# Linear attention of a decoder: keys and queries by four batches, norms by products

**Profiler page.** How to read it: one execution, slowest core, us unless ns; L and a number is a source line. 1 busy time by engine, 2 the same in 40 slices (tenths; PEclk the granted TensorE clock), 3 DMA queues, 4 the chain that set the end, 5 groups by cost and what they waited for, 6 DMA issues and landing times. The chain is left out here.

```text
span 1997.7 us, 34568 instructions
## 1 busy us (share of the span) xinstructions
PE 1489.2 (75%) x13107; PEld 1077.9 (54%) x13107; DVE 1240.3 (62%) x2882; ACT 774.2 (39%) x1704; POOL 421.0 (21%) x481
## 2 busy tenths in 40 slices
PE   4895416869989799998699988999999798300016
PEld 2563414436655677776688875566666466200014
DVE  2796574669958555555566655644433488787663
ACT  2782002437642455554355653522222287100003
POOL 1540002444200124444223220000000232100021
PEclk9898556979989899999799998999999999655558
DMA  2000000000010100000300000000000000121100
GB/s 80 2 3 3 0 8 21 1 33 2 2 63 1 43 1 2 1 2 1 127 2 2 1 2 19 1 1 1 1 1 1 23 3 3 49 37 32 34 8 21
DMA packets 29634, 31.83 MB, mean 16 GB/s; under 512 B 5456, under 2 KB 24865, under 8 KB 28833
## 3 DMA queue, kind: packets, MB, share of 16 engines
q1 hardware_dynamic: 29473, 29.66, 5.3%
HBM read 25.45 MB, written 4.19 MB: 15 GB/s over the span
## 5 line engine op out<-in xcount | busy, mean ns | idle before, releaser
L1788 DVE TENSOR_TENSOR sub_hid<-sub_act_g,psum 128x512 f32<-128x512 f32 x160 | 109.6, 686 | 172.3 <-ACT sub_act_g L1763 171.4
L1763 ACT ACTIVATE sub_act_g<-psum 128x512 f32<-128x512 f32 x160 | 95.1, 597 | 294.3 <-PE psum L1723 294.2
L1733 PEld LDWEIGHTS psum<-sub_experts_d,sub_hid 128*128 128x128 f32 x1280 | 165.5, 191 | 76.5 <-issue 61.7
L1733 PE MATMUL psum<-sub_experts_d,sub_hid 128*128 128x128 f32 x1280 | 170.6, 277 | 6.5 <-DVE sub_hid L1788 6.3
L1722 PE MATMUL psum<-all_XT,sub_experts_g 128*128 128x512 f32 x320 | 168.1, 607 | 2.0 <-DVE sub_hid L1788 2.0
L1723 PE MATMUL psum<-all_XT,sub_experts_u 128*128 128x512 f32 x320 | 165.8, 600 | 0.0
L253 POOL TENSOR_SCALAR all_X<-all_X,sub_norm_st 128x128 f32<-128x128 f32 x44 | 37.1, 853 | 599.9 <-DVE sub_norm_st L237 587.4
L2357 PE MATMUL psum<-all_ident,sub_count 16*128 16x16 f32 x1 | 0.3, 285 | 208.8 <-DVEq L2438 208.8
L281 ACT ACTIVATE sub_norm_st<-sub_norm_st,all_eps 128x16 f32<-128x16 f32 x11 | 3.4, 308 | 302.9 <-DVE sub_norm_st L235 302.9
L473 PE MATMUL psum<-all_ident,sub_P 128*128 128x128 f32 x768 | 108.3, 286 | 7.2 <-ACT sub_PT L584 3.6
L2357 PEld LDWEIGHTS psum<-all_ident,sub_count 16*128 16x128 f32 x1 | 0.2, 178 | 209.6 <-DVEq L2438 209.6
(11 more groups left out here) (481 smaller groups left out, 3584.3 us busy)
## 6 DMA issues: line engine op xcount, KB each, us to landing
sub_experts_g<-in_f_g SPq DMA_DIRECT2D x1, 2048.0 KB
sub_experts_u<-in_f_u SPq DMA_DIRECT2D x1, 2048.0 KB
sub_experts_d<-in_f_d SPq DMA_DIRECT2D x1, 2048.0 KB
dist_scratch<-sub_dist SPq DMA_DIRECT2D x4, 256.0 KB, 2.9
sub_dist_rows<-dist_scratch SPq DMA_DIRECT2D x8, 128.0 KB, 3.4
costs_scratch<-sub_cost_rows SPq DMA_DIRECT2D x8, 128.0 KB, 3.0
sub_here<-costs_scratch SPq DMA_DIRECT2D x8, 128.0 KB, 3.9
sub_gates<-gate_scratch SPq DMA_DIRECT2D x8, 128.0 KB, 2.7
```

The source lines that it names most:

```text
L1733: last = mm(m.PS[:, 4 + e % 2, j * 128:(j + 1) * 128], hid[:, e % 2, c, j * 128:(j + 1) * 128], wd[:, chunks * e + c, :], start=(c == 0), ...
L1763: act.activation(act_g[:, n % 2, :], m.PS[:, 2 * (n % 2), :], ACT.Silu).then_inc(silued.sem, 1)
L1788: dve.tensor_tensor(hid[:, e % 2, u % chunks, :], act_g[:, n % 2, :], m.PS[:, 2 * (n % 2) + 1, :], ALU.mult).then_inc(freed.sem, 1)
```

**Old kernel.**

| what | value |
|---|---|
| median of 3 runs | 2016.52 us (2006.29 to 2016.55) |
| profiled execution: its own time | 1999.46 us |
| profiled execution: span | 1997.7 us |
| TensorE busy | 1489.2 us (75% of the span) |
| VectorE busy | 1240.3 us (62%) |
| ScalarE busy | 774.2 us (39%) |
| GpSimd busy | 421.0 us (21%) |
| mean granted TensorE clock | 0.872 |

**Computes.**

```python
def _L0_xattn_ref(query, key, value, key_padding_mask, Wq, bq, Wk, bk, Wv, bv, Wo, bo):
    ...
    q = query @ Wq.T + bq
    k = key @ Wk.T + bk
    v = value @ Wv.T + bv
    q = 1.0 + jax.nn.elu(q)
    k = 1.0 + jax.nn.elu(k)
    k = jnp.where(key_padding_mask[:, :, None], 0.0, k)
    q = q.reshape(b, n, h, dh).transpose(0, 2, 1, 3)
    k = k.reshape(b, n, h, dh).transpose(0, 2, 1, 3)
    v = v.reshape(b, n, h, dh).transpose(0, 2, 1, 3)
    q = _l2_normalize(q, axis=2)
    k = _l2_normalize(k, axis=3)
    kv = jnp.einsum('bhnd,bhne->bhde', k, v)
    out = jnp.einsum('bhnd,bhde->bhne', q, kv)
    out = out.transpose(0, 2, 1, 3).reshape(b, n, d)
    return out @ Wo.T + bo
```

**Patch.** Keys are now made by channels like queries, four batches to one product; their bias goes into ScalarE's exponential and into one VectorE instruction that takes the product out of PSUM (max of z + 1 and of min(exp z, 1)). ScalarE squares; a product of the keys' squares with the head mask gives the norms by rows, and accumulation gives the queries' norms by channels. The product that transposes keys back to rows is scaled by the norm and the mask as it leaves PSUM. The output weights are multiplied into the masked sums of each batch before the queries, and the queries' norm is applied in the copy between. The output bias is added to `X` by GpSimd. All is one block, unrolled in four groups of four batches, the back part in the order 0, 1, 3, 2.

```diff
--- before.py
+++ after.py
@@ -939,21 +939,53 @@
 def linear_attention(m, A):
     nc = m.nc
+    G = 4
+    GROUPS = NB // G
+    LATE = (0, 1, 3, 2)
     with ExitStack() as ctx:
         def sb(name, shape, dt=F32):
             return m.sb(ctx, name, shape, dt)
         wq, wkv, wo = sb("w_q", [128, 128]), sb("w_kv", [128, 256]), sb("w_o", [128, D])
-        bq, bkv, bo = sb("b_q", [128, 1]), sb("b_kv", [128, 256]), sb("b_o", [128, D])
+        bcol, bv, bo = sb("b_col", [128, 2]), sb("b_v", [128, 128]), sb("b_o", [128, D])
         block_mask, mask8 = sb("block_mask", [128, 128]), sb("mask8", [128, NB], U8)
-        yield ([(wq[:], A["x0_q"]), (wkv[:], A["x0_kv"]), (wo[:], A["x0_o"]), (bq[:], A["x0_bq"]),
-                     (bkv[:], A["x0_bkv"].partition_broadcast(128)), (bo[:], A["x0_bo"].partition_broadcast(128)),
-                     (block_mask[:], A["c_block"]), (mask8[:], A["mask_k"])])
+        yield ([(wq[:], A["x0_q"]), (wkv[:], A["x0_kv"]), (wo[:], A["x0_o"]), (bcol[:, 0:1], A["x0_bq"]),
+                (bcol[:, 1:2], A["x0_bkv"][0:128].unsqueeze(1)), (bv[:], A["x0_bkv"][128:256].partition_broadcast(128)),
+                (bo[:], A["x0_bo"].partition_broadcast(128)), (block_mask[:], A["c_block"]), (mask8[:], A["mask_k"])])
+        bcol1, keep = sb("b_col1", [128, 2]), sb("keep", [128, NB])
         Q, K, V = (sb(n, [128, NB, 128]) for n in ("Q", "K", "V"))
-
-        projected, stored = m.named("projected", NB), m.named("stored", NB)
-        opening = Opening(m, ctx, (1, 2, 3, 5))
+        eq, ek = sb("exp_q", [128, NB, 128]), sb("exp_k", [128, NB, 128])
+        square = sb("square", [128, NB, 128])
+        unit, mixed, gain = (sb(n, [128, NB, 128]) for n in ("unit", "mixed", "gain"))
+        ssq, roots, shares = sb("ssq", [128, NB]), sb("roots", [128, NB * NH + NB]), sb("shares", [128, NB * NH + NB])
+        k_made, k_exp, k_taken, k_squared = (m.named(n, GROUPS) for n in ("projected", "elu_exp", "stored", "sq_ready"))
+        q_made, q_exp, q_taken = (m.named(n, GROUPS) for n in ("q_made", "exped", "q_ready"))
+        v_made, v_taken, k_turned, k_unit = (m.named(n, GROUPS) for n in ("v_made", "v_ready", "probs_turned", "qk_unit"))
+        kv_made, kv_masked, mix_made, mix_scaled = (m.named(n, GROUPS) for n in ("kv_made", "kv_masked", "o_made", "o_moved"))
+        y_ready = m.named("y_ready", GROUPS)
+        summed, rooted, q_share, biased = (m.named(n) for n in ("norm_sums", "norm_roots", "elu_low", "added"))
+        opening = Opening(m, ctx, (4, 5, 6, 7))
+        def four(t, g):
+            return t[:, G * g:G * g + G, :]
+        def flat(t, g):
+            return four(t, g).rearrange("p a c -> p (a c)")
+        def block4(bank):
+            return m.PS[:, bank, :].rearrange("p (a c) -> p a c", a=G)
+        def by_head(t, g):
+            return t[:, G * NH * g:G * NH * g + G * NH].unsqueeze(2).to_broadcast([128, G * NH, 8])
         with nc.Block() as block:
             @block.sync
             def _(sp):
@@ -962,127 +994,171 @@
             @block.gpsimd
             def _(pool):
                 opening.gpsimd(pool)
+                opening.ready(pool, GROUPS - 1)
+                pool.tensor_tensor(m.X[:], m.X[:], bo[:].unsqueeze(1).to_broadcast([128, NB, D]), ALU.add).then_inc(biased.sem, 1)
+            @block.tensor
+            def _(pe):
+                mm = nc.tensor.matmul
+                def keys(g):
+                    mm(m.PS[:, g, :], wkv[:, 0:128], flat(m.CT, g), start=True, stop=True).then_inc(k_made.sem, 1)
+                def queries(g):
+                    opening.ready(pe, g)
+                    mm(m.PS[:, 4 + g, :], wq[:], flat(m.XT, g), start=True, stop=True).then_inc(q_made.sem, 1)
+                def values(g):
+                    pe.wait_ge(k_taken.sem, k_taken.at(0, g))
+                    for j in range(G):
+                        last = mm(m.PS[:, g, j * 128:(j + 1) * 128], m.CT[:, G * g + j, :], wkv[:, 128:256], start=True, stop=True)
+                    last.then_inc(v_made.sem, 1)
+                def sums(g):
+                    if g == 0:
+                        pe.wait_ge(q_taken.sem, q_taken.at(0, 2))
+                    pe.wait_ge(k_squared.sem, k_squared.at(0, g))
+                    for b in range(G * g, G * g + G):
+                        last = mm(m.PS[:, 6, NH * b:NH * b + NH], square[:, b, :], m.headmask[:], start=True, stop=True)
+                    if g == GROUPS - 1:
+                        last.then_inc(summed.sem, 1)
+                def turn_keys(g):
+                    if g == 2:
+                        pe.wait_ge(rooted.sem, rooted.at(0))
+                    else:
+                        pe.wait_ge(q_taken.sem, q_taken.at(0, g))
+                    for j in range(G):
+                        last = nc.tensor.transpose(m.PS[:, 4 + g, j * 128:(j + 1) * 128], K[:, G * g + j, :], m.ident[:])
+                    last.then_inc(k_turned.sem, 1)
+                def products(g):
+                    pe.wait_ge(k_unit.sem, k_unit.at(0, LATE.index(g)))
+                    pe.wait_ge(v_taken.sem, v_taken.at(0, g))
+                    for j in range(G):
+                        last = mm(m.PS[:, 4 + g, j * 128:(j + 1) * 128], V[:, G * g + j, :], unit[:, G * g + j, :],
+                                  start=True, stop=True)
+                    last.then_inc(kv_made.sem, 1)
+                def mix(g):
+                    pe.wait_ge(kv_masked.sem, kv_masked.at(0, LATE.index(g)))
+                    for j in range(G):
+                        last = mm(m.PS[:, g, j * 128:(j + 1) * 128], mixed[:, G * g + j, :], wo[:], start=True, stop=True)
+                    last.then_inc(mix_made.sem, 1)
+                def output(g):
+                    pe.wait_ge(mix_scaled.sem, mix_scaled.at(0, LATE.index(g)))
+                    for j in range(G):
+                        last = mm(m.PS[:, 4 + g, j * 128:(j + 1) * 128], Q[:, G * g + j, :], gain[:, G * g + j, :],
+                                  start=True, stop=True)
+                    last.then_inc(y_ready.sem, 1)
+                opening.loaded(pe)
+                for g in range(GROUPS):
+                    keys(g)
+                opening.turn(pe, range(GROUPS))
+                for g in range(GROUPS):
+                    queries(g)
+                for g in range(GROUPS):
+                    values(g)
+                for g in range(GROUPS):
+                    sums(g)
+                for g in LATE:
+                    turn_keys(g)
+                for i in range(GROUPS + 2):
+                    if i < GROUPS:
+                        products(LATE[i])
+                    if 1 <= i < GROUPS + 1:
+                        mix(LATE[i - 1])
+                    if i >= 2:
+                        output(LATE[i - 2])
             @block.scalar
             def _(act):
                 opening.scalar(act)
                 act.preload_act_table(ACT.Exp)
-                opening.move(act, range(4))
-
-            @block.tensor
-            def _(pe):
-                opening.turn(pe, range(4))
-                for b in range(NB):
-                    ps = m.PS[:, 4 * (b % 2), :]
-                    opening.ready(pe, b // 4)
-                    if b >= 2:
-                        pe.wait_ge(stored.sem, stored.at(0, b - 2))
-                    nc.tensor.matmul(ps[:, 0:128], wq[:], m.XT[:, b, :], start=True, stop=True)
-                    nc.tensor.matmul(ps[:, 128:384], m.CT[:, b, :], wkv[:], start=True, stop=True).then_inc(projected.sem, 1)
+                opening.loaded(act)
+                for g in range(GROUPS):
+                    act.wait_ge(k_made.sem, k_made.at(0, g))
+                    act.activation(flat(ek, g), m.PS[:, g, :], ACT.Exp, bias=bcol[:, 1:2]).then_inc(k_exp.sem, 1)
+                opening.move(act, range(GROUPS))
+                for g in range(GROUPS):
+                    act.wait_ge(q_made.sem, q_made.at(0, g))
+                    act.activation(flat(eq, g), m.PS[:, 4 + g, :], ACT.Exp, bias=bcol[:, 0:1]).then_inc(q_exp.sem, 1)
+                act.preload_act_table(ACT.Sqrt)
+                for g in range(GROUPS):
+                    act.wait_ge(k_taken.sem, k_taken.at(0, g))
+                    act.activation(flat(square, g), flat(K, g), ACT.Square).then_inc(k_squared.sem, 1)
+                for g in range(GROUPS):
+                    act.wait_ge(q_taken.sem, q_taken.at(0, g))
+                    for b in range(G * g, G * g + G):
+                        last = act.activation(eq[:, b, :], Q[:, b, :], ACT.Square, accum_out=ssq[:, b:b + 1])
+                act.drain()
+                act.activation(roots[:, NB * NH:], ssq[:], ACT.Sqrt)
+                act.wait_ge(summed.sem, summed.at(0))
+                act.activation(roots[:, 0:NB * NH], m.PS[:, 6, 0:NB * NH], ACT.Sqrt).then_inc(rooted.sem, 1)
+                act.wait_ge(q_share.sem, q_share.at(0))
+                for g in LATE:
```

(140 more changed lines are left out.)

**Outcome.** Change in run time: -2.7%.

| what | before | after |
|---|---|---|
| median | 2012.93 us (2006.29 to 2016.55, 4 runs) | 1958.47 us (1956.59 to 1961.05, 4 runs) |
| profiled execution: its time / its span | 1999.46 / 1997.7 us | 1961.05 / 1959.3 us |
| the linear attention alone, first instruction to first of the next sublayer | 92.35 us | 43.51 us |

The ratio is 0.9734, with a 95% interval of 0.9701 to 0.9767: 54.5 us less, where 28 were forecast. The sublayer alone gives 92.35 - 43.51 = 48.8 us. That lies within the interval, which is 46.9 to 60.2 us of 2012.93.

The account below looks back on a forecast made before the run. No one engine bounds the 92.0 us throughout: VectorE passes leave TensorE idle, then the loop's steps follow one another. Terms 36 + 26 + 2 = 64 us, 28 less, about 1988; lower earlier times pull it to 1986 us, range 1970 to 1997.

Parts of the forecast that it names:

- 36 us up to the first division of the keys by their norms: Front: opening, key and query products, squares of queries, then roots, reciprocals and mask put the first division near 36 us.
- 28 behind it: Back part: 48 products at about 26 us, plus about 2 us for one group's division ahead and addition with statistics behind.
- The 48 products cost 26.33 us at the granted clock of 0.54, and I expect most of that to stay: Back part: products in fours by three interleaved steps still cost about 26 us of TensorE, less if the clock rises.
- The sixteen squares of queries cost ScalarE 417 + 256 ns each, about 10.8 us, and the first division stands near 36 us: Norms: squares with sums run serially after a table load and four key squares (some 4 us); roots to mask add about 4.
- Two instructions of 607 ns, four keys and four queries cost about 10 us: Front: each 128x512 matrix takes two instructions, about 1.2 us; four keys and four queries cost about 10 us.
- the 17 forecast: Front: with exponentials, transposes and copies, the last query is taken near 17 us from the start.
- Values, VectorE's takes and the squares of the keys lie beside this: Front: values, VectorE's takes (686 ns for 512 columns) and key squares run beside the key and query products, adding no term.
- The strongest way to be slower: Back part: waits between groups keep engines taking turns, TensorE at low clock; 108 us, ending at 2032 us; chance of slower 0.02.

**Why the direction was right and the size was not.**

**The main cause.** The sublayer fell from 92.35 to 43.51 us because both of its halves were replaced: the projections and norms, where TensorE stood idle for 28.2 us while VectorE passed over whole arrays, and the loop, where the engines worked in turn. In their place stand groups of four batches that overlap. Each half was tried alone. The new front with the old loop brings the sublayer to 72.11 us (20.2 less), the old front with the new back part to 66.96 us (25.4 less). Together that is 45.6 of the 48.8 us by which it fell. The other 3.2 were not tried by themselves; the two halves as tried had a block boundary between them and all four divisions ahead of it, and in the changed kernel three of the divisions lie among the products. Each half also gives VectorE less to do, since ScalarE and TensorE now make the sums for the norms and GpSimd adds the bias: 22.2 us of VectorE up to the first division instead of 39.4 ahead of the loop, and 11.1 in the back part instead of 18.5 in the loop. How much of each gain is that and how much the overlap was not tried apart.

The forecast had 36 us up to the first division of the keys by their norms and 28 behind it; 26.9 and 16.6 were measured.

**"The 48 products cost 26.33 us at the granted clock of 0.54, and I expect most of that to stay": this step failed, by the most.** They cost 13.6 us, and from the first division to the next sublayer the back part took 16.6 us (205.93 - 189.35), against the 28 forecast. The 26.33 us were the products' durations in a loop that let TensorE wait, and the prediction kept them at the low clock; what a risen clock would give was left without a price.

That the order of work decides shows from both sides. Behind an idle stretch of 29 us the new back part, with the old blocks ahead of it, still took 16.10 us, and the clock rose within it. With TensorE kept busy by extra products all through the old block without products, the old loop still took 40.00 us instead of 41.4: it began at the high level, and the clock fell back in its third turn, from 4.47 us a turn to 5.11. The Trainium skill, "TensorE: Matmul & The Clock Gate", Part 1, has two levels, 1.2 and 2.4 GHz, and the high one is released by activity. The trace agrees, with a granted clock of 0.50 at the start of the back part and 1.00 from 195.03 us on, and 1.19 us against 0.72 for the same four instructions.

Both the dense order and the clock count, and this can be estimated from the trace after. At the low level the first sixteen instructions of the back part took 3.58 us up to the start of the next (193.67 - 190.09), so 96 would take some 21.5 us; at the high level eight take 0.89 us, so 96 would take some 10.7. Of the 12.7 us by which the products became cheaper, dense order is thus worth about 5 and the risen clock about 8, by this estimate. In the old loop, which waits at either level, the high clock would be worth only some 5 us of 41.4 (8 x 0.64).

The waits themselves stand in the view of waits (engine, line, waited for: us in total, times, longest). The loop before, 212.2 to 253.6 us:

```profile
DVE sub_tmp L329 <- PE psum L1062: 14.4, 8, 1.9
PE psum L1058 <- DVE sub_kv L1078: 12.4, 8, 1.8
```

The back part after, 189.35 to 205.63 us:

```profile
DVE sub_mixed L1148 <- PE psum L1039: 4.9, 4, 2.0
...
PE psum L1039 <- DVE sub_unit L1142: 0.5, 1, 0.5
PE psum L1052 <- ACT sub_gain L1105: 0.3, 1, 0.3
```

In the loop VectorE and TensorE each waited for the other once a turn, 26.8 us in all. In the back part TensorE waits 0.8 us.

**"The sixteen squares of queries cost ScalarE 417 + 256 ns each, about 10.8 us, and the first division stands near 36 us": this step failed too, in size and in path.** The first division stood at 26.9 us (189.35 - 162.42). The two durations were added though they overlap, and they were those of an exponential out of PSUM. In the changed kernel a square with its sum begins 0.29 us after the one before, from 177.63 to 182.42 us, so 4.8 us for sixteen:

```profile
177.94 0.29 ACT L1095 ACTIVATE sub_exp_q<-sub_Q 128x128 f32<-128x128 f32 x1
...
178.14 0.19 ACT L1095 ACTIVATION_READ_ACCUMULATOR sub_exp_q<-sub_Q 128x1 f32 x1
178.23 0.29 ACT L1095 ACTIVATE sub_exp_q<-sub_Q 128x128 f32<-128x128 f32 x1
...
179.97 6.10 PE L1022 MATMUL psum<-all_headmask,sub_square 128*128 128x16 f32 x32 [2.32 <-DVE sub_Q L1115]
...
186.11 0.39 ACT L1099 ACTIVATE sub_roots<-psum 128x256 f32<-128x256 f32 x1 [3.40 <-PE psum L1022]
```

Nor do they stand in a row behind the last query and the squares of the keys: the first begins at 177.63 us, and the last query is taken at 181.07. And they do not end last: the sums of the keys' squares on TensorE, which the prediction did not price, take 6.10 us at a granted clock of 0.58, end at 186.07 us and release the roots, while ScalarE stands idle for 3.40 us.

**"Two instructions of 607 ns, four keys and four queries cost about 10 us": too dear for the same reason.** In the profile after, such instructions last 592 ns each, but eight of them took 3.67 us from first start to last end, as their durations overlap. So keys and queries took 7.3 us. The keys ran beside the opening's statistics. That the last query was taken 18.6 us from the start, near the 17 forecast, is luck: this error and the next one go opposite ways.

**"Values, VectorE's takes and the squares of the keys lie beside this": right only in part.** GpSimd's addition of the bias has no term in the sum. It held one VectorE pass from SBUF to SBUF for 3.6 us more (4.01 instead of 0.42). With the addition begun after the last query was taken, that query was taken at 15.1 us and the sublayer took 37.03 us instead of 43.51. This error worked against the others.

**The strongest way to be slower, engines taking turns at the low clock for 108 us, did not come about:** TensorE was busy for 36.35 of 43.5 us, at a mean clock of 0.84.

**What stays open.** The medians differ by 54.5 us and the sublayer by 48.8; the rest is within the interval. Between the two profiled spans the difference is only 38.4 us, since the other sublayers together took 10 us more in the profile after. The profiled execution of the kernel before, at 1999.46 us, is the shortest on record of that kernel; the others lie between 2004.87 and 2016.55 us. Of the 10 us, 5 are in the biased cross attention, whose instructions are the same in all kernels. It took 159.4 us in the profile before and 159.5 in that of the run with TensorE kept busy in the old block without products, and 164.4 after the change, 166.2 and 166.6 with either half alone, and 167.1 with the bias added later. Where these 5 us lie is shown in the last section; whether they follow from the change or differ from one execution to the next was not tried.

**What to carry to other kernels.**

Where a loop makes two engines wait for each other once a turn, take the cost of its products from how closely they start in a dense stretch of the same trace and not from their durations in the loop, and work it out at both levels of the clock: here the clock fell to the low level in the loop even when the loop began at the high one, and rose to the high level in the dense order even behind 29 us of idle TensorE. Durations of pipelined instructions are not to be added; look for the distance between starts. Before work is moved to an idle engine, ask which passes of its neighbours it will run beside.

**What the runs showed of the hardware that was not expected.**

GpSimd's whole-array addition (4.53 us) held a VectorE pass with its one input in SBUF until the addition had ended (4.01 us instead of 0.42), while a pass that read one operand from PSUM and one from SBUF took 0.75 us beside it, as elsewhere. The Trainium skill, "GPSIMD Engine Reference", 1. Specifications, says that the two engines share SBUF interfaces and names VectorE's instructions with two SBUF inputs or in a two-port mode as those that contend. The run with the addition moved agrees: the pass was back at 0.42 us, and the four passes that take the values out of PSUM, now beside the addition, took 2.48 us against 2.47. No run here shows in which mode the held pass ran.

The same shows in the biased cross attention, in a VectorE pass with both inputs in SBUF that runs beside GpSimd's products, minimum/median/maximum in ns, before:

```profile
L662 DVE TENSOR_TENSOR sub_P<-psum,sub_mx x32: 1223/1225/1226, 56.7 to 1684.1; 128x1024 f32<-128x1024 f32 x32
L662 DVE TENSOR_TENSOR sub_P<-sub_P,sub_mx x16: 1224/1226/3011, 439.1 to 549.6; 128x1024 f32<-128x1024 f32 x16
```

and after:

```profile
L662 DVE TENSOR_TENSOR sub_P<-sub_P,sub_mx x16: 1224/2002/3011, 392.4 to 507.7; 128x1024 f32<-128x1024 f32 x16
```

The form that reads PSUM takes 1.22 us every time; the one from SBUF takes up to 3.01 us. The timelines show which of the two engines waits, first a turn before, then one after:

```profile
482.45 1.22 DVE L662 TENSOR_TENSOR sub_P<-sub_P,sub_mx 128x1024 f32<-128x1024 f32 x1
482.46 2.12 POOL L521 TENSOR_TENSOR sub_kx<-sub_KT,sub_four 128x512 f32<-128x512 f32 x1
```

```profile
461.41 1.04 POOL L521 TENSOR_TENSOR sub_kx<-sub_KT,sub_four 128x512 f32<-128x512 f32 x1
...
461.53 2.00 DVE L662 TENSOR_TENSOR sub_P<-sub_P,sub_mx 128x1024 f32<-128x1024 f32 x1
```

In these two turns the instruction that began first took its usual time, and the other took 0.8 to 1.1 us more; VectorE's pass was ahead by 0.01 us in the first, GpSimd's product by 0.12 in the second. The sixteen passes took 25.6 us in all before and 30.0 after, most of the 5 us by which this sublayer differs. That GpSimd is the cause there too was not tried by moving its products.
